# Folding the output projection into the attention state, and scaling q instead of the numerator, in the last stage of a fused attention kernel

### Which function is being tuned?

```python
qkv = jnp.einsum('oc,bchw->bohw', w_qkv, x)
dw = jax.lax.conv_general_dilated(qkv, w_dw, window_strides=(1, 1), padding=[(2, 2), (2, 2)], ..., feature_group_count=qkv.shape[1])
agg = jnp.einsum('goi,bgihw->bgohw', w_pw, dw.reshape(B, G, I, H, W)).reshape(B, G * O, H, W)
ms = jnp.concatenate([qkv, agg], axis=1)
# per batch and head, d = 8: q, k = relu(.), v padded with a column of ones
kv = jnp.einsum('bhnd,bhne->bhde', k, v)
out = jnp.einsum('bhnd,bhde->bhne', q, kv)
out = out[..., :-1] / (out[..., -1:] + ATT_EPS)
p = jnp.einsum('oc,bchw->bohw', w_proj, att)      # 128 outputs from 256 channels
return x + (p * inv[None, :, None, None] + (bn_beta - bn_mean * inv)[None, :, None, None])
```

### What does the change do?

The projection is multiplied once per batch into the state (`fused_hi`, `fused_lo`), before the steps begin: eight transposes and eight products for each half. In a step, the denominators come from eight small matmuls with 32 output columns each (four column tiles, one for each 128 tokens); VectorE adds the epsilon and inverts them as 128 x 128; eight matmuls of 32 contracted rows each (four row tiles) spread the inverses over the channels (`ps_b`); VectorE multiplies q by them; ScalarE and GpSimd split the scaled q; and six f32r products give the projected result. The first half's q is one plain float32 matmul instead of three f32r ones. The steps now run over the batches inside a band of 512 tokens, as each batch has a state of its own at a fixed place.

```diff
             dve.tensor_tensor(keep["wqkv_lo"][:], wqkv_t[:], keep["wqkv_hi"][:].bitcast(F32), ALU.subtract)
+            dve.tensor_copy(keep["wq1"][:], wqkv_t[:, 0:C])
             dve.wait_ge(upper, 2)
-            dve.tensor_tensor(keep["wproj_lo"][:], ps_t[:, C:3 * C], keep["wproj_hi"][:].bitcast(F32), ALU.subtract)
             dve.tensor_copy(keep["wv_t"][:], ps_t[:, 0:C]).then_inc(kept, 1)
...
-    UNROLL = BATCH_STEPS
-    LAST = 5
+    UNROLL = B
+    BANDS = BATCH_STEPS
+    LAST = 4
...
+        q1 = sb("q1", [P, 4, STEP])
         ksum = sb("ksum", [P, 2, B])
-        nums = sb("kv_and_ksum", [P, 2, B * NUM])
-        den, den_inv = sb("den", [P, STEP_TILES, 2, HEADS]), sb("den_inv", [P, STEP_TILES, 2, HEADS])
-        att = sb("att", [P, 2, STEP_TILES, 2, C])
-        att_t = sb("att_t", [P, 2, 2, STEP])
-        att_hi, att_lo = sb("att_t_hi", [P, 2, 2, STEP], F32R), sb("att_t_lo", [P, 2, 2, STEP], F32R)
+        state = sb("kv_state", [P, 2, B, C])
+        state_t = sb("kv_state_t", [P, 2, B, C])
+        dsel = sb("ksum_by_head", [P, 2, B, 2 * HEADS])
+        fused_hi, fused_lo = sb("fused_hi", [P, 2, B, C], F32R), sb("fused_lo", [P, 2, B, C], F32R)
+        den, den_inv = sb("den", [P, P]), sb("den_inv", [P, 2, P])
+        qs = sb("q_scaled", [P, 2, 2, STEP])
+        qs_hi, qs_lo = sb("q_scaled_hi", [P, 4, 2, STEP], F32R), sb("q_scaled_lo", [P, 4, 2, STEP], F32R)
...
         ps_q = bank("ps_q", [P, STEP])
-        ps_n = bank("ps_n", [P, STEP_TILES, 512])
-        ps_t = [bank(f"ps_t{s}", [P, STEP_TILES, P]) for s in range(2)]
-        ps_p = bank("ps_p", [P, STEP])
+        ps_d = bank("ps_d", [P, 4, P])
+        ps_b = bank("ps_b", [P, STEP_TILES, 512])
+        ps_p = [bank(f"ps_p{i}", [P, STEP]) for i in range(2)]
...
+        turn = [[ps_q[:].rearrange("p (b c) -> p b c", c=C), ps_d[:]],
+                [ps_p[i][:].rearrange("p (b c) -> p b c", c=C) for i in range(2)]]
...
+            def load(r, j):
+                if past(r, 1) or j >= AHEAD:
+                    load_x1(sp, keep, x1_dram, BANDS * j + r, x1[j], x1_loaded[j])
                 sp.dma_start(q2[j].rearrange("p (t i) -> p t i", i=P),
-                             qa_dram[bass.ds(n * STEP_TILES, STEP_TILES), :, :].rearrange("t c i -> c t i")).then_inc(q2_loaded[j], 16)
-
...
+                    sp.dma_start(out[jd:jd + 1, :, bass.ds(rd * STEP, STEP)].rearrange("a c t -> (a c) t"),
                                  result[:, jd % 4, :]).then_inc(stored[jd % 4], 16)
...
-            def slot(b, j):
-                n = UNROLL * b + j
-                (bq, jq), (bn_, jn), (bt, jt), (bp, jp) = (back(b, j, lag, UNROLL) for lag in (1, 2, 3, LAST))
-                if within(bq, B):
-
-                    pe.wait_ge(x1_lo_done, n)
-                    if past(n, 2):
-                        pe.wait_ge(q_out, n - 1)
-                    pe.matmul(ps_q[:], keep["wqkv_hi"][:, 0:C], x1_hi[:, jq % 2, :], start=True, stop=False)
-                    pe.matmul(ps_q[:], keep["wqkv_lo"][:, 0:C], x1_hi[:, jq % 2, :], start=False, stop=False)
-                    pe.matmul(ps_q[:], keep["wqkv_hi"][:, 0:C], x1_lo[:, jq % 2, :], start=False, stop=True).then_inc(q_mm, 1)
-                if within(bp, B):
-
-                    pe.wait_ge(att_lo_done, n - LAST + 1)
-                    if past(n, LAST + 1):
-                        pe.wait_ge(result_done, n - LAST)
-                    for s in range(2):
-                        hi, lo = att_hi[:, jp % 2, s, :], att_lo[:, jp % 2, s, :]
-                        rows = slice(s * C, (s + 1) * C)
-                        pe.matmul(ps_p[:], keep["wproj_hi"][:, rows], hi, start=s == 0, stop=False)
-                        pe.matmul(ps_p[:], keep["wproj_lo"][:, rows], hi, start=False, stop=False)
-                        mm = pe.matmul(ps_p[:], keep["wproj_hi"][:, rows], lo, start=False, stop=s == 1)
-                    mm.then_inc(p_mm, 1)
-                if within(bn_, B):
-
-                    pe.wait_ge(q_out, n - 1)
-                    pe.wait_ge(q2_loaded[jn], 16 * (bn_ + 1))
-                    if not past(n, 3):
-                        pe.wait_ge(nums_ready, 2)
-                    for t in range(STEP_TILES):
-                        if past(n, 3):
-
-                            pe.wait_ge(att_done, STEP_TILES * (n - 3) + t + 1)
-                        for s in range(2):
-                            q = (q2[jn] if s else q1[:, jn % 2, :])[:, t * P:(t + 1) * P]
-                            mm = pe.matmul(ps_n[:, t, s * NUM:(s + 1) * NUM], q, nums[:, s, bass.ds(bn_ * NUM, NUM)],
-                                           start=True, stop=True)
-                    mm.then_inc(n_mm, 1)
-                if within(bt, B):
-                    pe.wait_ge(att_done, STEP_TILES * (n - 2))
-                    if past(n, 4):
-                        pe.wait_ge(t_out, n - 3)
+            def slot(r, j):
+                n = UNROLL * r + j
+                (rd, jd), (rb, jb), (rp, jp) = (back(r, j, lag, UNROLL) for lag in (1, 2, LAST))
+                if within(rb, BANDS):
+
+                    pe.wait_ge(inv_done, n - 1)
+                    if past(n, 3):
+                        pe.wait_ge(qs_done, 2 * (n - 2))
                     for s in range(2):
                         for t in range(STEP_TILES):
-                            mm = pe.transpose(ps_t[s][:, t, :], att[:, jt % 2, t, s, :], ident)
-                    mm.then_inc(t_mm, 1)
+                            rows = slice(t * QUADRANT, (t + 1) * QUADRANT)
+                            at = s * P
+                            mm = pe.matmul(ps_b[:, t, at:at + P], keep["consts"][rows, SELECT + s * C:SELECT + (s + 1) * C],
+                                           den_inv[rows, jb % 2, :], start=True, stop=True)
+                    mm.then_inc(bc_mm, 1)
+                if within(rp, BANDS):
+
+                    if past(n, LAST + 2):
+                        pe.wait_ge(result_done, n - LAST - 1)
+                    for s in range(2):
+                        pe.wait_ge(qs_lo_done, 2 * (n - LAST) + s + 1)
+                        hi, lo = qs_hi[:, jp % 4, s, :], qs_lo[:, jp % 4, s, :]
+                        pe.matmul(ps_p[jp % 2][:], fused_hi[:, s, jp, :], hi, start=s == 0, stop=False)
+                        pe.matmul(ps_p[jp % 2][:], fused_lo[:, s, jp, :], hi, start=False, stop=False)
+                        mm = pe.matmul(ps_p[jp % 2][:], fused_hi[:, s, jp, :], lo, start=False, stop=s == 1)
+                    mm.then_inc(p_mm, 1)
+                if within(r, BANDS):
+
+                    pe.wait_ge(x1_loaded[j], 16 * (r + 1))
+                    if past(n, 1):
+                        pe.wait_ge(q_out, n)
+                    pe.matmul(ps_q[:], keep["wq1"][:], x1[j], start=True, stop=True).then_inc(q_mm, 1)
+                if within(rd, BANDS):
+
+                    pe.wait_ge(q_out, n)
+                    pe.wait_ge(q2_loaded[jd], 16 * (rd + 1))
+                    if past(n, 2):
+                        pe.wait_ge(den_done, n - 1)
+                    for s in range(2):
+                        for t in range(STEP_TILES):
+                            q = (q2[jd] if s else q1[:, jd % 4, :])[:, t * P:(t + 1) * P]
+                            mm = pe.matmul(ps_d[t * QUADRANT:(t + 1) * QUADRANT, 0, :], dsel[:, s, jd, :], q,
+                                           start=s == 0, stop=s == 1)
+                    mm.then_inc(den_mm, 1)
...
+            for s in range(2):
+                pe.wait_ge(state_ready, s + 1)
+                for b in range(B):
+                    mm = pe.transpose(turn[s][b // 4][:, b % 4, :], state[:, s, b, :], ident)
+                    if b % 4 == 3:
+                        mm.then_inc(turned_mm, 1)
+            for s in range(2):
+                for b in range(B):
+                    if b % 4 == 0:
+                        pe.wait_ge(turned_out, 2 * s + b // 4 + 1)
+                    mm = pe.matmul(turn[s][b // 4][:, b % 4, :], state_t[:, s, b, :], keep["wproj_t"][:, s * C:(s + 1) * C],
+                                   start=True, stop=True)
+                    if b % 4 == 3:
+                        mm.then_inc(fused_mm, 1)
+            pe.wait_ge(fused_lo_done, 2 * 2)
...
         def _(act):
-            def x1_upper(b, j):
-                n = UNROLL * b + j
-                act.wait_ge(x1_loaded[j], 16 * (b + 1))
-                if past(n, 2):
-                    act.wait_ge(q_mm, n - 1)
-                act.copy(x1_hi[:, j % 2, :], x1[j]).then_inc(x1_hi_done, 1)
-
-            def slot(b, j):
-                n = UNROLL * b + j
-                (bx, jx), (bq, jq), (bt, jt) = (back(b, j, lag, UNROLL) for lag in (-1, 1, 3))
-                if within(bq, B):
-                    act.wait_ge(q_mm, n)
-                    if past(n, 3):
-                        act.wait_ge(n_mm, n - 2)
-                    act.activation(q1[:, jq % 2, :], ps_q[:], ACT.Relu).then_inc(q_out, 1)
```

(228 more changed lines are left out.)

12 lines of the change are left out of this document (1 added, 11 removed).

### What does the profiler show before the change?

The page is one execution under the profiler, slowest core; times in us unless marked ns, Lnnn a source line. Parts: engine busy times, 40 slices in busy tenths (PEclk is TensorE's granted clock), DMA queues, the critical chain, the costliest instruction groups (busy, mean ns, idle before and its releaser), DMA issues. The chain is left out here.

```text
span 1494.5 us, 39625 instructions
## 1 busy us (share of the span) xinstructions
PE 1411.2 (94%) x13559; PEld 1285.7 (86%) x13559; DVE 1234.5 (83%) x2416; ACT 954.4 (64%) x1671; POOL 487.9 (33%) x375
## 2 busy tenths in 40 slices
PE   5999999999977999999999999999999899999998
PEld 4888888888867999888899988899998799999997
DVE  4777777777768999999999999999997666767665
ACT  3666666666656767766676776666674466666664
POOL 3343334343330111111011111001110477777775
PEclk8999999999998999999999999999999899999999
DMA  5557576676749766677866667786662455555552
GB/s 128 171 180 226 173 226 191 209 210 186 224 147 273 195 165 170 164 187 194 205 163 161 166 166 191 193 204 161 160 163 64 143 165 157 163 156 160 165 156 72
DMA packets 265758, 259.78 MB, mean 174 GB/s; under 512 B 13440, under 2 KB 226688, under 8 KB 259584
## 3 DMA queue, kind: packets, MB, share of 16 engines
q1 hardware_dynamic: 265728, 259.40, 63.3%
HBM read 158.69 MB, written 100.66 MB: 174 GB/s over the span
## 5 line engine op out<-in xcount | busy, mean ns | idle before, releaser
L726 PE MATMUL ps_dw<-raw_hi,hankel_hi 128*128 128x256 f32 x1152 | 347.9, 302 | 23.4 <-DVE raw_lo L891 10.3
L728 PE MATMUL ps_dw<-raw_hi,hankel_lo 128*128 128x256 f32 x1152 | 331.9, 288 | 0.0
L727 PE MATMUL ps_dw<-raw_lo,hankel_hi 128*128 128x256 f32 x1152 | 331.6, 288 | 0.0
L726 PEld LDWEIGHTS ps_dw<-raw_hi,hankel_hi 128*128 128x128 f32 x1152 | 220.5, 191 | 32.9 <-issue 32.9
L891 DVE TENSOR_TENSOR raw_lo<-raw_stage,raw_hi 128x256 fp32r<-128x256 f32 x384 | 234.2, 657 | 11.7 <-ACT raw_hi L829 6.8
L829 ACT CAST raw_hi<-raw_stage 128x512 fp32r<-128x512 f32 x192 | 228.4, 1190 | 9.0 <-DMA raw_stage<-raw_qkv 9.0
L727 PEld LDWEIGHTS ps_dw<-raw_lo,hankel_hi 128*128 128x128 f32 x1152 | 220.6, 192 | 0.0
L728 PEld LDWEIGHTS ps_dw<-raw_hi,hankel_lo 128*128 128x128 f32 x1152 | 220.3, 191 | 0.0
L887 DVE TENSOR_TENSOR hankel_lo<-hankel,hankel_hi 128x768 fp32r<-128x768 f32 x192 | 186.4, 971 | 8.2 <-ACT hankel_hi L824 8.0
L1173 POOL TENSOR_TENSOR att_t_lo<-att_t,att_t_hi 128x1024 fp32r<-128x1024 f32 x64 | 151.3, 2364 | 87.8 <-ACT att_t_hi L1146 87.8
L824 ACT CAST hankel_hi<-hankel 128x768 fp32r<-128x768 f32 x192 | 161.3, 841 | 5.0 <-DVE dw_v L961 4.1
(11 more groups left out here) (146 smaller groups left out, 3415.3 us busy)
## 6 DMA issues: line engine op xcount, KB each, us to landing
raw_stage<-raw_qkv SPq DMA_DIRECT2D x48, 1024.0 KB, 8.6
raw_qkv<-raw_stage SPq DMA_DIRECT2D x15, 3072.0 KB, 12.7
hankel<-in_taps SPq DMA_DIRECT2D x96, 292.0 KB, 5.7
hankel<-in_taps SPq DMA_DIRECT2D x96, 290.0 KB, 6.5
x_in<-in_x SPq DMA_DIRECT2D x64, 256.0 KB, 3.6
x_steps<-x SPq DMA_DIRECT2D x64, 256.0 KB, 2.7
q_aggregated<-raw_stage SPq DMA_DIRECT2D x256, 64.0 KB, 2.0
raw_stage<-q_aggregated SPq DMA_DIRECT2D x64, 256.0 KB, 3.3
```

The costliest lines, as they stand in the source:

```text
L726: pe.matmul(out, hankel_hi[k][:, c, at], raw_hi[k][:, c, :, tiles], start=m == 0, stop=False)
L727: pe.matmul(out, hankel_hi[k][:, c, at], raw_lo[k][:, c, :, tiles], start=False, stop=False)
L728: mm = pe.matmul(out, hankel_lo[k][:, c, at], raw_hi[k][:, c, :, tiles], start=False, stop=m == 2)
```

### What were the times without the change?

| | |
|---|---|
| time, median of 3 runs | 1499.79 us (1498.54 to 1503.43) |
| the profiled execution: time / span | 1496.38 us / 1494.5 us |
| granted TensorE clock, mean | 0.987 |
| busy, whole span | PE 94%, VectorE 83%, ScalarE 64%, GpSimd 33% |
| last stage | from about 1162 us to the end, 64 steps |
| 1300 to 1400 us: busy of 100 us | PE 100.00, DVE 69.68, ACT 63.62, POOL 73.52; DMA share 0.54, 160 GB/s |
| chain that ended last | ps_n 9%, ps_t 4%, ps_p 6%, ps_q 3% of the span |

### Did it help?

Slower: a run takes 2.0% more time than it did.

| | before | changed |
|---|---|---|
| time, median | 1499.23 us (1498.54 to 1503.43, 4 runs) | 1526.5 us (1523.6 to 1539.49, 4 runs) |
| ratio | | 1.0196, 95% interval 1.0166 to 1.0225 |
| the profiled execution: span | 1494.5 us | 1523.9 us |
| mean granted TensorE clock | 0.987 | 0.983 |
| typical step of the last stage | 4.92 us | 5.24 us |

A forecast was written before the change was run, and what follows sets the result against it. TensorE was taken to bound the last stage, with a wait for the inverse added to each step. The sum was 1500 + 34 (longer steps) + 8 (folding the state) = 1542 us, range 1500 to 1575.

The forecast's parts named there:

- TensorE's own work: Last stage, each step: TensorE's pieces come to about 3.9 us, one less than the 4.92 us before.
- 1.0 for the spreading: Each step: eight spreading matmuls, 16 records of 128 output columns, at 0.065 us each, about 1.0 us.
- 0.65 for the denominators: Each step: 16 column-tiled records of 128 columns, 0.5 us with full overlap, 1.0 if half as well; 0.65 taken.
- The q term: Each step: plain float32 q, scaled from 144-column numerator products to 512 columns, about 0.87 us, 0.17 more.
- the column-tiled group that it went by: Basis for the denominators: tiles of 32 columns passed 34-column records in about 0.015 us.
- The wait: Between denominators and next spreading: TensorE idle 1.5 us each step (0.42 to reciprocal's start, 0.95 reciprocal, about 0.15 drain and hand-overs).
- The step: Last stage: a step becomes about 5.45 us, 0.53 more; over 64 steps 34 us more.
- Folding the state: Before the first step: 16 transposes 1.7 us, 16 products 3.9, copies between, partly offset by cheaper filling; about 8 us.
- The way to the other side: Last stage: tiles run four at a time, step 3.2 us work plus 1.4 waiting, about 1487 us; chance of faster 0.12.
- A rival that fell: Last stage, both orders changed: VectorE or transfers hold the pace, step above 4.7 us, time above 1490; no chance given.

### Why was the prediction right, and which of its terms were off?

**The cause.** The changed kernel is 27 us slower because TensorE waits 1.43 us in each of the 64 steps for VectorE's inverse. The denominator product is the last piece of a step and the product that spreads the inverses the first of the next, so epsilon (0.30 us), reciprocal (0.97 us) and the hand-overs lie between them with nothing else to run. That outweighs the 1.11 us of TensorE's work that the change saves: 5.24 us a step instead of 4.92. With the same instructions in an order that puts projection and q between denominators and spreading, and VectorE's result ahead of its scaling, the step fell to 3.68 us and the kernel took 1423.64 us, 5% under the kernel before. A second reciprocal in the same place lengthened the full-clock step by 0.80 us, almost what the reciprocal itself takes there.

**TensorE's own work: direction right, sizes partly off.** The prediction took 3.9 us, made of 1.0 for the spreading, 1.39 for the projection, 0.87 for the plain float32 q and 0.65 for the denominators. Measured: 0.73, 1.60, 0.86 and 0.62, together 3.81. The q term scaled well from the columns of the old numerator products. The spreading was taken from row-tiled products at 0.065 us a record and passed at 0.046. The denominators' 0.65 us came close by choice and not by the sum: the column-tiled group that it went by, 0.46 us for 32 records of 34 columns, scales to 0.87 us for 16 of 128 columns. The projection lost 0.2 us that the prediction did not have: its first product takes 0.43 us in the chain where the other five take 0.23. It does so behind the row-tiled spreading, and just as well in the reordered kernel, behind the column-tiled denominators. The Trainium skill, in "TensorEngine Tiling (Array Packing)", section "Tiling Modes", says that changing the tiling mode drains the engine. The trace agrees with it on the way out of the tiles: in the kernel before, with no tiles in its steps, the same product took 0.23 us, and the first product of 512 columns took 0.23 or 0.24 behind the small plain float32 transposes. No run isolated the cause, and the end of a product is modelled in the trace, so the 0.2 us may in part belong to the tiled group ahead.

**The wait: right.** Expected at 1.5 us, measured at 1.43.

**The step.** Expected at 5.45 us, measured at 5.24, so 20.5 us over 64 steps and not 34. The largest errors nearly cancel: the spreading was 0.27 us too dear and the projection 0.21 us too cheap. What is left are small terms on the same side, 0.07 us of waiting, 0.04 us in q and denominators, and 0.04 us by which 5.45 lies above the sum of its own terms, 3.91 and 1.5.

**Folding the state: over-sized.** The prediction put 8 us on the transposes and products ahead of the first step, net of the filling. Filling and draining together cost 2.2 us more than before. The way to the first step was dear: TensorE's first product for a step's q starts 12.7 us after the stage does (1162.19 to 1174.85) instead of 2.0 us (1161.90 to 1163.90), and the folding transposes and products alone pass in 7.8 us (1165.69 to 1173.46) instead of the 5.6 us of the sum, with the clock at 0.50 from 1165.6 to 1170. What the prediction sized too small is what came back: 8.5 of these 10.7 us, in the filling and draining steps.

**The clock: not in the prediction.** In the profiled execution four steps lost about 1.6 us each, 6.4 us in all, because the granted clock fell to 1.2 GHz for part of the projection and q. What TensorE had done before does not set these steps apart: one began behind 1.56 us of idle time, as every eighth step does, and three behind 1.48 us like most (the timeline's idle time, a little over the chain's 1.43). In the second profiled execution of the same kernel one step was prolonged, behind 1.56 us. With the wait covered no step of the last stage was prolonged in this way, nor with about 0.4 us of waiting (TensorE's order alone changed); with 2.3 us, made by a second reciprocal whose result is not used, about every other step was. The two misses, a step and a filling too dear and the clock left out, partly cancel, which is why 1542 us lay no further from 1526.5.

**The way to the other side.** It was said that small tiles at 0.5 us each would bring a step to 4.6 us and the time to about 1487. The small products did come in cheaper than the sum had them, at 0.73 and 0.62 us, but not by enough, and the dearer first product of the projection took 0.2 us back.

**A rival that fell.** That VectorE or the transfers would set the pace anyway: with the orders of both engines changed, VectorE works about 41 of 50 us and the transfers run at 215 GB/s, and TensorE does not wait. But VectorE's order counts: with TensorE's order alone changed, the kernel took 1454.5 us and a step 4.15 us, because the inverse then stood behind 1.87 us of scaling and result, against 1.20 us of scaling alone (1302.43 to 1303.63) with the result ahead of it.

### What carries over to other kernels?

Before counting what a change saves on the bounding engine, follow each small result that leaves this engine and comes back, and see which pieces stand between the two in the engine's order; a pipeline with lags of whole steps can still have its last piece feed its first. Moving one block of TensorE's behind independent work was worth 72 us here, more than twice what the change cost, and a second block on VectorE 31 us more. The helping engine's order deserves the same attention: there, what is waited for goes first.

### What did the runs show of the hardware?

- In a step of 5.24 us, a wait of about 1.5 us can cost more than itself, and erratically: the changed kernel had four prolonged steps in one profiled execution and one in another, and its time spread from 1521.94 to 1539.49 us over eight runs.
- Changing the order of the eight spreading products lengthened the step by only 0.02 us, and yet 27 steps ran partly at 1.2 GHz instead of one (1560.4 us against 1525.04 on the same chip). The prolonged steps come in groups, as if the step beat against something periodic; that is a suspicion, no run tested it, and why this order has more of them stays open.
- Row-tiled products of 32 rows and 128 columns passed at 0.046 us a record (0.73 us for 16) when neighbours lay on different tiles and at 0.047 (0.75 us) when they lay on the same one, against 0.122 us for the full products of 144 columns before. In the trace their records start four at a time, four within 0.02 us in the changed kernel, and four more about 0.11 us later; one full transpose of 128 columns took 0.109 us (0.87 us for eight). Why the order tile by tile costs the group no more than 0.02 us stays open.
